# A KAN layer taken tile by tile into the product ahead of it

## The diff under test

The KAN layer's block is gone. Its steps stand in the channel mix's block, by tile of 128 tokens. TensorE makes the transposes and the input product of tiles 0 and 1 between the matmuls of the next tile of the second product, and their output products two tiles later; those of tiles 2 and 3 follow the product. The first tile of the product waits for the rounded groups one by one, and for the rests one by one. `unit`, `acc` and `inner` lie over spent buffers, and each tile has all its eight inner results in a buffer of its own parity. GpSimd adds `bout` to X of a tile when its XN is made. The core of the diff:

```diff
+            def turn(t):
+                after.tensor(pe, t, bank(t), s.XN, s.ident[:])
+
+            def inputs(t):
+                pe.wait_ge(after.xt_ready, t + 1)
+                for c in range(KC):
+                    last = nc.tensor.matmul(bank(t)[:, 0:P], win[:, c, :], s.XT[:, c, t * P:(t + 1) * P], start=(c == 0), stop=(c == KC - 1))
+                last.then_inc(S["u_ps"], 1)
+
+            def outputs(t):
+                pe.wait_ge(S["acc"], HALF * (t + 1))
+                nc.tensor.matmul(bank(t), acc[:, t * P:(t + 1) * P], wout[:], start=True, stop=True).then_inc(S["o_ps"], 1)
+
             pe.wait_ge(S["v_split"], 2 * HC)
-            pe.wait_ge(S["h_hi"], HC)
+            pe.wait_ge(S["gate_in"], NT)
+            pe.wait_ge(s.loaded["kan"], 64)
             for t in range(NT):
                 k = 0
+                pe.wait_ge(S["relu"], HC - 3 + t)
                 for x, w in ((hidden_hi, fwv_hi[:]), (hidden_hi, fwv_lo[:]), (hidden_lo, fwv_hi[:])):
-                    if k == 2 * HC:
-                        pe.wait_ge(S["h_lo"], HC)
                     for g in range(HC):
+                        if t == 0 and k < HC:
+                            pe.wait_ge(S["h_hi"], g + 1)
+                        if t == 0 and k >= 2 * HC:
+                            pe.wait_ge(S["h_lo"], g + 1)
+                        if t >= 2 and k == 4:
+                            outputs(t - 2)
+                        if t in (1, 2) and k == 20:
+                            turn(t - 1)
+                        if t in (1, 2) and k == 28:
+                            inputs(t - 1)
                         last = nc.tensor.matmul(bank(4 + t), x[:, g, t * P:(t + 1) * P], w[:, g, :], start=(k == 0), stop=(k == 3 * HC - 1))
                         k += 1
                 last.then_inc(S["kv_ps"], 1)
+            turn(2), inputs(2), turn(3), outputs(2), inputs(3), outputs(3)
...
             square(HC - 1)
+            act.wait_ge(s.loaded["kan"], 64)
+            for t in range(NT):
+                after.scalar(act, t, bank(t), s.XT)
+                act.wait_ge(S["u_ps"], t + 1)
+                nc.scalar.activation(unit[:, t * P:(t + 1) * P], bank(t)[:, 0:P], ACT.Identity,
+                                     bias=kan[:, 3 * HALF:3 * HALF + 1]).then_inc(S["unit"], 1)
+                act.wait_ge(S["unit"], t + 1)
+                if t >= 2:
+                    act.wait_ge(S["acc"], HALF * (t - 1))
+                for i in range(HALF):
+                    nc.scalar.activation(inner[:, t % 2, i, :], unit[:, t * P:(t + 1) * P], ACT.Relu, bias=b1[:, i:i + 1],
+                                         scale=w1[:, i:i + 1]).then_inc(S["inner"], 1)
...
+            def inner_sum(t):
+                part = acc[:, t * P:(t + 1) * P]
+                for i in range(HALF):
+                    dve.wait_ge(S["inner"], HALF * t + i + 1)
+                    if i == 0:
+                        v.tensor_scalar(part, inner[:, t % 2, 0, :], w2[:, 0:1], kan[:, 3 * HALF + 1:3 * HALF + 2],
+                                        ALU.mult, ALU.add).then_inc(S["acc"], 1)
+                    else:
+                        dve.wait_ge(S["acc"], HALF * t + i)
+                        v.scalar_tensor_tensor(part, inner[:, t % 2, i, :], w2[:, i:i + 1], part, ALU.mult, ALU.add).then_inc(S["acc"], 1)
+
+            def add_output(t):
+                dve.wait_ge(S["biased"], t + 1)
+                dve.wait_ge(S["o_ps"], t + 1)
+                v.tensor_tensor(s.X[:, t, :], s.X[:, t, :], bank(t), ALU.add).then_inc(S["out_done"], 1)
+
+            residual(0), inner_sum(0), residual(1), inner_sum(1), residual(2), add_output(0), residual(3)
+            add_output(1), inner_sum(2), add_output(2), inner_sum(3), add_output(3)
```

More of the change, by code:

```diff
@@ L28 @@
 KAN_M, KAN_I = 64, 16
+HALF = KAN_I // 2
 EPS = 1e-5
@@ L1986, in channel_mix @@
     fwv_lo = m.rounded("fwv")
+    xa_at = m.at
     xa, diff = m.tensor("xa2", [P, KC, B, PADDED]), m.tensor("diff2", [P, KC, B, SQ])
+    xr_at = m.at
     xr, gate = m.tensor("xr2", [P, KC, B, SQ]), m.tensor("gate2", [P, NT, D])
@@ L1994, in channel_mix @@
     assert m.at <= s.fwk_at, m.at - s.fwk_at
+    win, wout, kan, bout = s.kan["win"], s.kan["wout"], s.kan["kan"], s.kan["bout"]
+    w1, b1, w2 = kan[:, 0:HALF], kan[:, HALF:2 * HALF], kan[:, 2 * HALF:3 * HALF]
+    spent = Region(nc, xa_at)
+    unit, acc, inner = spent.tensor("unit", [P, TOK]), spent.tensor("acc", [P, TOK]), spent.tensor("inner", [P, 2, HALF, P])
+    assert spent.at <= xr_at
     tr = Turned(nc, sem, s, "b10_", vec, "ln2_g", "ln2_b")
     S = {n: sem("b10_" + n) for n in ("l_v mixed k_hi k_lo x_hi x_lo h_ps relu squared h_hi h_lo one v_split r_ps gate_in kv_ps "
-                                      "x_sum x_done dve_step").split()}
+                                      "x_sum x_done dve_step u_ps unit inner acc biased o_ps out_done stored").split()}
     bank = s.bank
@@ L2008, in _ @@
                 sp.dma_start(t[:], src).then_inc(s.loaded["kan"], 16)
+            for t in range(NT):
+                sp.wait_ge(S["out_done"], t + 1)
+                sp.dma_start(s.out[:, t, :], s.X[:, t, :]).then_inc(S["stored"], 16)
+            sp.wait_ge(S["stored"], 16 * NT)
         @block.gpsimd
@@ L2022, in _ @@
                 nc.gpsimd.tensor_tensor(s.X[:, t, :], s.X[:, t, :], s.x0[:, t, :], ALU.add).then_inc(S["x_sum"], 1)
+            pool.wait_ge(s.loaded["kan"], 64)
             for t in range(NT):
                 after.pool(pool, t)
+                pool.wait_ge(after.tile_ready, t + 1)
+                nc.gpsimd.tensor_tensor(s.X[:, t, :], s.X[:, t, :], bout[:], ALU.add).then_inc(S["biased"], 1)
         @block.tensor
@@ L2124, in _, with residual @@
                 rest_of_hidden(g)
-            for t in range(NT):
+            def residual(t):
                 out = flat(y[:])[:, t]
@@ L2134, in _ @@
                 after.apply(dve, t, s.X, s.XN)
[L2137 to L2199, removed]
@@ L2261, in perceiver_kernel @@
         channel_mix(nc, step, s, n6, n7)
-        kan_layer(nc, step, s, n7)
 def by_chunk(a):
```

## What the kernel has to compute

```python
# channel mix
xc = _ln(x, ln2_g, ln2_b)
xx2 = _shift(xc)
xk2 = xc * cm_k + xx2 * (1 - cm_k)
xr2 = xc * cm_r + xx2 * (1 - cm_r)
kk = jnp.square(jax.nn.relu(jnp.einsum('btc,hc->bth', xk2, ffn_Wk)))   # 2048 hidden
kv = jnp.einsum('bth,ch->btc', kk, ffn_Wv)                             # the second product
rkv = jax.nn.sigmoid(jnp.einsum('btc,oc->bto', xr2, ffn_Wr)) * kv
x_block = x + rkv
x = x_in + x_block                                                     # residual around the block
# KAN layer on layernorm(x); 64 units, 16 inner functions each
s = jnp.einsum('btd,dm->btm', _layernorm(x), Win) + bin_
h = jax.nn.relu(s[..., None] * W1 + b1)
g = jnp.einsum('btmh,mh->btm', h, W2) + b2
x = x + jnp.einsum('btm,md->btd', g, Wout) + bout
```

## Baseline

| what | value |
|---|---|
| median of 3 runs (lowest to highest) | 1521.74 us (1520.28 to 1524.32) |
| profiled execution: its time, its span | 1517.1 us, 1515.1 us |
| TensorE busy over the span | 1413.3 us (93%) |
| VectorE, ScalarE, GpSimd busy | 727.6, 509.7, 368.6 us |
| granted TensorE clock 1440 to 1480 us | 1.00 |
| granted clock 1480 to 1490, 1490 to 1500, 1500 to 1516 us | 0.80, 0.69, 0.79 |
| VectorE busy in 1450 to 1460 us, inside the second product | 2.81 us of 10 |
| ScalarE busy in the same 10 us | 0.00 us |
| mean of one inner activation of 128x512 on ScalarE (L2184) | 800 ns |

### Its profile

The page is one execution under the profiler, slowest core; times in us unless marked ns, Lnnn a source line. Parts: engine busy times, 40 slices in busy tenths (PEclk is TensorE's granted clock), DMA queues, the critical chain, the costliest instruction groups (busy, mean ns, idle before and its releaser), DMA issues. The chain is left out here.

```text
span 1515.1 us, 26710 instructions
## 1 busy us (share of the span) xinstructions
PE 1413.3 (93%) x11200; PEld 1054.6 (70%) x11200; DVE 727.6 (48%) x1337; ACT 509.7 (34%) x839; POOL 368.6 (24%) x228
## 2 busy tenths in 40 slices
PE   7879988899989999999999999999999997997995
PEld 6747765455447788888787888888878865434783
DVE  6659769798463323323322233223232233676833
ACT  3414322333121153333432534334325343613702
POOL 7111000000140422222332313122313111306911
PEclk9799969999989999999999999999999999999997
DMA  5403100102024121111110211111102016003000
GB/s 204 167 1 132 42 35 1 77 0 84 0 91 143 57 63 33 52 38 57 37 55 30 64 33 52 38 57 39 55 28 64 23 51 256 1 0 132 0 1 28
DMA packets 49573, 88.01 MB, mean 58 GB/s; under 512 B 28584, under 2 KB 41136, under 8 KB 46128
## 3 DMA queue, kind: packets, MB, share of 16 engines
q1 hardware_dynamic: 49456, 86.32, 16.4%
HBM read 76.61 MB, written 9.70 MB: 57 GB/s over the span
## 5 line engine op out<-in xcount | busy, mean ns | idle before, releaser
L1338 POOL TENSOR_TENSOR ctx_hi<-ctx_raw,one 128x1536 fp32r<-128x1536 f32 (+1 forms) x32 | 91.5, 2860 | 567.3 <-DMA ctx_raw<-in_ctx 347.0
L1536 ACT COPY ET<-PS 128x512 f32<-128x512 f32 (+1 forms) x224 | 129.5, 585 | 277.0 <-PE PS L1440 201.6
L1639 DVE TENSOR_SCALAR_CACHE_REDUCE E<-PS 128x384 f32<-128x384 f32 (+1 forms) x256 | 131.8, 571 | 180.6 <-PE PS L1417 180.1
L1608 DVE TENSOR_TENSOR V<-PS,vbias 128x512 f32<-128x512 f32 (+1 forms) x104 | 71.8, 691 | 193.0 <-PE PS L1384 192.8
L1384 PE MATMUL PS<-ctx_raw_r,wk_hi 128*128 128x384 f32 (+1 forms) x512 | 128.2, 355 | 0.0
L1384 PE MATMUL PS<-wv_lo,ctx_hi 128*128 128x512 f32 (+1 forms) x416 | 127.6, 406 | 0.0
L1543 ACT ACTIVATE E<-E,peak 128x1601 f32<-128x1601 f32 x64 | 103.5, 1622 | 66.9 <-DVE peak L1644 66.9
L1440 PE MATMUL PS<-ident,E 128*128 128x128 f32 (+1 forms) x832 | 122.9, 273 | 0.0
L1384 PE MATMUL PS<-ctx_hi,wk_hi 128*128 128x384 f32 (+1 forms) x512 | 120.6, 357 | 1.5 <-POOL ctx_raw_r L1341 1.5
L1384 PE MATMUL PS<-wv_hi,ctx_hi 128*128 128x512 f32 (+1 forms) x416 | 120.4, 411 | 0.8 <-issue 0.8
L1341 POOL TENSOR_TENSOR ctx_raw_r<-ctx_raw,ctx_hi 128x1536 fp32r<-128x1536 f32 (+1 forms) x32 | 116.9, 3654 | 2.5
(11 more groups left out here) (320 smaller groups left out, 2217.0 us busy)
## 6 DMA issues: line engine op xcount, KB each, us to landing
ctx_raw<-in_ctx SPq DMA_DIRECT2D x24, 768.0 KB, 4.4
ctx_raw<-in_ctx_first SPq DMA_DIRECT2D x8, 900.0 KB, 4.5
rel_scr<-rel_out SPq DMA_DIRECT2D x8, 640.0 KB, 3.6
fwk<-in_fwk SPq DMA_DIRECT2D x1, 4096.0 KB, 12.2
fwv<-in_fwv SPq DMA_DIRECT2D x1, 4096.0 KB, 12.5
corr<-rel_scr SPq DMA_DIRECT2D x64, 48.0 KB
p_scr<-E SPq DMA_DIRECT2D x16, 192.0 KB, 2.3
near<-p_scr SPq DMA_DIRECT2D x64, 48.0 KB
```

What stands on the lines that cost most here:

```text
L1338: nc.gpsimd.tensor_tensor(ctx_hi[r][:, :, 0:n], ctx_raw[r][:, :, 0:n], one[:].unsqueeze(1).broadcast_to([P, KC, n]), ALU.mult).then_inc(S[ ...
L1536: nc.scalar.copy(ET[0:n, j % ET_RING, :], src[0:n, :]).then_inc(S["et_out"], 1)
L1608: v.tensor_tensor(V[0:rows, at % V_RING, :], bank(4 + NUMBER[unit] % 2)[0:rows, :], vbias[0:rows, :], ALU.add).then_inc(S["v_out"], 1)
L1639: v.tensor_scalar(E[:, p, k0:k0 + n], bank(r)[:, 0:n], 1.0, None, ALU.mult, ALU.max, accum_out=tops[:, p, c:c + 1]).then_inc(S["s_out"], 1)
```

## Measured

The edit hardly moved the run time (-0.47%).

| | before | changed |
|---|---|---|
| median (lowest to highest), 10 runs each | 1523.66 us (1520.28 to 1526.86) | 1515.63 us (1511.24 to 1519.34) |
| ratio, 95% interval | | 0.9953 (0.9939 to 0.9966) |
| profiled execution, its span | 1515.1 us | 1517.2 us |

The ratio is 7.2 us of 1523.66, with an interval of 5.2 to 9.3 us; the two medians themselves lie 8.0 us apart. The profiled execution of the changed kernel is longer than that of before, though. The code up to the channel mix is the same in both, and it ended 9 us later in the second: the last matmul of the first product ends at 1436.97 us before and at 1446.13 after.

What follows compares the result with a forecast made beforehand. TensorE was taken as the limit inside the second product, one chain of 512-token steps as the end. Wait -2.3, end -10.8, work taken into the product +5.3 make -7.8 us: 1514 us, range 1509 to 1519.

Steps and rivals of the forecast that it cites:

- The wait ahead of the second product: Before the second product: TensorE's idle 2.33 us until ScalarE squares the last group goes, 2.3 us off.
- The work taken into the product: Inside the second product: two tiles' transposes, input and output products cost TensorE 2.6 us a tile, 5.3 in all, without waiting.
- the slack of the eight steps: Inside the second product: a tile's eight steps end about 1.5 us ahead of its output product.
- The end: From the last product's end to the last sum: 18.1 us instead of 28.9, 10.8 off.
- the other terms: In the end: XN 4.0, sums 0.7 each, eight steps 3.5 twice, unit and first inner 0.8, input product 1.8, hand-overs 0.3.
- an output product: In the end, for tiles 2 and 3: two passes at 0.70, 1.4 us each.
- The input product of tile 3: In the end: eight passes of 128 columns at about 0.22, as the transposes show, 1.8 us.
- The narrow step: KAN steps in the end: 0.75 us on 512 columns becomes perhaps 0.35 with 0.1 of hand-over, eight take 3.5.
- the way to the other side: Narrow steps stay near 0.85 us: tail shrinks under 5 us, interleaved output products each stall TensorE 1.5 us, 1524 us.

## Looking back

### Why the prediction was right, and where its sizes were off

The main cause of the 7.2 us (ratio 0.9953, 0.9939 to 0.9966) is that the end behind the last product shrank from 28.9 to 19.8 us, because the KAN layer goes through it in pieces of 128 tokens, each of which begins when its own tokens are there and runs beside the others on the engines. Together with 2.3 us of idle TensorE time that is gone, and 4.4 us of work that TensorE took into the product, this makes 7.0 us less between the end of the first product and the last sum. The prediction was 7.8 us less and 1514 us; the median is 1515.63 us. That the two come so close is in part luck: the end gained 1.7 us less than predicted and the insertions cost 0.9 us less, which nearly cancel; and the 1514 us stand on a median of 1521.74 us before, which became 1523.66 with ten runs. Sets of runs differ by several us too: one kernel gave ratios of 0.9957 and 0.9988 in two sets.

**The wait ahead of the second product.** Predicted: 2.3 us off, since the last squared group is ready before the fifteen others have passed. Right: it was ready about 1 us before the sixteenth matmul. TensorE went from one product to the other without an idle gap. With the waits alone changed, the stretch from the end of the first product to TensorE's last result was 44.0 us instead of 46.6 (2.55 us less), and in the kernel with all but the waits an idle gap of 2.44 us came back.

**The work taken into the product.** Predicted: 5.3 us for two tiles, no stall. The part on stalls is right: no insertion shows idle time, though the slack of the eight steps ahead of their output product was 0.9 us and not 1.5. The size was too high by 0.9 us: 0.44 for the transposes, 0.89 for the input product and 0.86 for the output product are 2.19 a tile, 4.4 for two. The input product was taken at 1.0 to 1.4 us; eight passes of 128 columns take 0.11 each at the full clock. The product itself had been put at some 46 us, and without the insertions it takes 44.2; the sum did not use that number.

**The end.** Predicted: 28.9 down to 18.1 us. The mechanism was right, the size of two terms was not; it measured 19.8. The two are 1.9 us together, and the other terms came out 0.2 us shorter than predicted. First, an output product was taken at 1.4 us, from a mean of 0.70 per pass in the kernel before. That mean mixed both levels of the clock: of those eight passes the first four took 3.45 us at a granted clock of 0.50, and the rest 2.12 us at 0.94. The input product of tile 3 was sized from transposes that had run at 0.50 throughout, and came out right (1.8 predicted, 1.7 measured behind the output product). In the changed kernel both output products in the end run at 1.2 GHz: 2.07 us from start to last result, twice, so 1.3 us more. With otherwise useless matmuls in TensorE's waits the granted clock stayed at 1.00, an output product took 1.13 us, the input product, which has no wait before it in either kernel, 1.05 instead of 1.92, and the end fell from 19.8 to 17.1 us. Here the trace agrees with the Trainium skill, "TensorE: Matmul & The Clock Gate", Part 1, that the clock is one of two levels, 1.2 or 2.4 GHz, set by how busy the array has been. Second, the first step of tile 2 on VectorE took 0.92 us instead of 0.35, because GpSimd was adding the bias to tile 3 at that time: with that add put off, the step took 0.34 and the stretch lost 0.57 us. The narrow step itself was sized well (0.45 with its hand-over, as predicted), so the way to the other side, steps that stay near 0.85 us whatever their width, did not come.

**What the gain of the end is not.** One could think that it comes from hiding two of four tiles under the product. It doesn't. With all four tiles behind the product, still in pieces of 128 tokens, the end took 22.6 us and the product its old 44 us; the ratio was 0.9952 (0.9936 to 0.9969), no worse than the changed kernel's. VectorE's first step came 3.8 us behind the product there, against 15.9 us in the kernel before. With the pieces the boundary between the two blocks went too, at which all engines had waited for the last tile's layer norm; from the trace before I estimate 3 us for the boundary alone (twelve of sixteen transposes, 2.7 us, and 0.3 us between the norm and the first of them), and no run shows how the gain divides between the two. The 2.9 us that the interleaving takes off the end cost 4.6 us of the engine that bounds the product.

**What the two parts are worth in time.** With the pieces but the old waits the ratio was 0.9974 (0.9959 to 0.9989), and by the stretch it is 4.3 us; with the new waits alone it was 0.9957 (0.9943 to 0.9971) the first time and 0.9988 (0.9973 to 1.0003) the second, and by the stretch it is 3.2 to 3.4 us. The two intervals do not overlap, and the difference was not traced. Of the 3.2 to 3.4 us, 2.55 are the wait and its restart; the other 0.7 to 0.9 lie in the unchanged end, whose matmuls met the rise and fall of the clock at other points: the transposes took 3.65 us before and 3.04 and 2.68 in the two traces.

### What to carry to other kernels

A layer that runs alone at the end, each engine waiting for the one before, can be worth cutting into pieces even when each piece pays fixed costs: eight steps cost VectorE 3.5 us per quarter where they cost 6.6 for the whole, and the end still fell by 9 us. Try the pieces behind the bounding stage before weaving them into it, because every product put there is paid in full at that engine's rate. And size the matmuls of a sparse end with rows taken at the clock that it will have, here the lower one, not with a group's mean over both.

### What the runs showed of the hardware

**The same code took 9 us more or less.** Up to the channel mix all kernels of this study hold the same instructions. Yet the cross attention's first key matmul came at 458.6 us in the profiled execution of before, 458.8 with the pieces alone, 463.0 and 465.8 in the two of the waits alone, and 468.0 in the changed kernel; from there to the last one it was 758 to 759 us in each. In the window from 200 to 300 us the granted clock was 0.85 in the first and 0.79 in the last, but also 0.85 in the one at 463.0. The spread of 9.4 us is more than the effect under study. One set of runs gave 0.9957 for a kernel that gave 0.9988 in the next, while its stretch between two fixed points of the trace repeated to 0.2 us. What part the clock has in the spread was not tried.

**VectorE stands behind GpSimd.** A first step that takes 0.35 us took 0.92 when GpSimd's add on SBUF operands had begun 0.43 us earlier; it ended 0.08 us after that add. It did so again with the pieces but the old waits (0.92 us) and with TensorE kept busy (0.94 us). With the four tiles behind the product the first step began 0.17 us ahead of the add, kept its 0.34, and the seven two-input steps after it took 3.90 instead of 3.08 us: the first of them took 1.17 us and ended 0.15 us after the add. The Trainium skill, "SBUF — State Buffer", section "Who interferes with whom", has this as a lock on a port pair that VectorE and GpSimd share, held for the whole instruction by whichever issues first, and needed by VectorE in its two-port modes or with two SBUF inputs against a GpSimd instruction that reads SBUF. The traces agree that the one which began second stood until the first had ended, for VectorE behind GpSimd; whether GpSimd's add was held in its turn by the step that had begun first can't be seen in its 1.30 us (1.27 in the changed kernel).

**ScalarE's narrow activation has a large fixed part.** The inner activation takes 800 ns on 512 columns and 480 on 128. The Trainium skill, "ScalarE: Activation LUTs", section "What ACT_TABLE_LOAD costs", gives 186 ns plus 0.833 per column, and 93 for each per-partition operand; with two of them an estimate is 799 and 479 ns, and the trace agrees. Eight of 128 columns took 3.19 us, which is 0.39 from one start to the next, against VectorE's 0.45. So a cheaper step on VectorE alone would have brought at most 0.06 us a step, an estimate from these two rates.
